# Attention stage walked by pairs of edge groups, and a group's denominators from one product with all its one-hots

### What is the reference?

```python
def _L0_gnn_ref(x, edge_index, W, att):           # N 6250, E 200000, D 128, H 4, C 32
    xh = (x @ W).reshape(-1, H, C)
    xi, xj = xh[dst], xh[src]
    alpha = (xi * a_i).sum(-1) + (xj * a_j).sum(-1)
    alpha = jax.nn.leaky_relu(alpha, 0.2)
    amax = jax.ops.segment_max(alpha, dst, num_segments=N)
    ex = jnp.exp(alpha - amax[dst])
    denom = jax.ops.segment_sum(ex, dst, num_segments=N)
    msg = xj * (ex / (denom[dst] + 1e-16))[..., None]
    return jax.ops.segment_sum(msg, dst, num_segments=N).reshape(-1, H * C)
...
x = _layernorm(x + _L0_gnn_ref(...))
x = _layernorm(x + _L1_gnn_ref(...))              # three message-passing layers over the same edges
```

### What does the change do?

Every stage of the attention loop that can do so now handles two groups in one instruction or one wait; `count` gives 2, and 1 for the last group and for extra windows. The denominators of a group come from one product of all 16 (tile, head) exponentials with all 128 one-hot columns; VectorE then keeps each tile's own block (`gat_own`), and sums the blocks (`gat_den4`, which was a ScalarE copy). The engines' orders are written out anew. Stages not shown (`pen`, `ma`, `r1`, `mid`, `r2`, `rhs`, `al0` to `al3`) are paired as `hi` is; `mx`, `mxs`, `mnew`, `dd`, `mkeep`, `tt`, `acc` stay one group each, and `e8s` runs once for each group behind one wait.

```diff
-        den4 = sb("den4", [H, 2, W])
-        al = sb("al", [P, 2, 4, T * H])
+        den4 = sb("den4", [T * H, 2, W])
+        den16 = selw[0:T * H, 0:2, :]
+        al = sb("al", [P, 4, 2, T * H])
...
-        rep4 = sb("rep4", [H, P])
+        rep4 = sb("rep4", [T * H, P])
...
+            def gat_exp(k0, off, done=gat):
+                n, b = count(k0, off, done), off % 4
+                act.wait_ge(done["dd"], 2 * k0 + (2 * off + 2 * n))
+                nc.scalar.activation(ee[:, b:b + n, :], dd[:, b:b + n, :], ACT.Exp).then_inc(done["ee"], n)
                 if reached(k0, off, 2, done):
+                    act.wait_ge(done["den"], k0 + off)
+                    act.wait_ge(done["R"], k0 + off)
+                act.wait_ge(done["al"][3], k0 + (off + n))
+                weights = al[:, 3, 0:n, :]
+                nc.scalar.activation(PP[3][:, 0:n * GE].rearrange("p (s c) -> p s c", c=C),
+                                     weights.rearrange("p j s -> p (j s)").unsqueeze(2).to_broadcast([P, n * T * H, C]),
+                                     ACT.Exp).then_inc(done["ex"], n)
+                nc.scalar.activation(ex4[:, 0:n, :], weights, ACT.Exp).then_inc(done["ex4"], n)
...
-            v.tensor_scalar(rep4[:, :], blkF[0:H, :], pF[0:H, 0:1], None, ALU.is_equal).then_inc(prep, 1)
+            v.tensor_scalar(rep4[:, :], blkF[0:T * H, :], pF[0:T * H, 2:3], None, ALU.is_equal).then_inc(prep, 1)
...
             def gat_selT(k0, off, done=gat):
+                n, b = count(k0, off, done), off % 4
                 if reached(k0, off, 4, done):
-                    dve.wait_ge(done["e8"], k0 + (off - 3))
-                    dve.wait_ge(done["pen"], k0 + (off - 3))
-                dve.wait_ge(*done["offsets"](0, k0, off))
-                make_selT(k0, off, selT16, P, pF[:, 1:2], done["selT"])
+                    dve.wait_ge(done["e8"], k0 + (off - 2))
+                    dve.wait_ge(done["pen"], k0 + (off - 2))
+                if b == 0:
+                    dve.wait_ge(*done["offsets"](0, k0, off))
+                v.tensor_scalar(selT16[:, b:b + n, :], relbc16[:, off % U:off % U + n, :], pF[:, 1:2], None,
+                                ALU.is_equal).then_inc(done["selT"], n)
             def gat_sel(k0, off, done=gat):
+                n, u = count(k0, off, done), off % U
                 if reached(k0, off, U, done):
-                    dve.wait_ge(done["nd"], k0 + (off - U + 1))
-                make_sel(k0, off, done["sel"])
+                    dve.wait_ge(done["nd"], k0 + (off - U + 2))
+                rel8 = rel_all[:, bass.ds(k0 * T + off * T, n * T)].unsqueeze(2).to_broadcast([P, n * T, W])
+                v.tensor_tensor(sel[:, u:u + n, :].rearrange("p j (t n) -> p (j t) n", t=T),
+                                iotaF[:, 0:W].unsqueeze(1).to_broadcast([P, n * T, W]), rel8,
+                                ALU.is_equal).then_inc(done["sel"], n)
...
             def gat_hi(k0, off, done=gat):
-                dve.wait_ge(done["ma"], k0 + (off + 1))
-                v.tensor_copy(sm16[:, off % 4, 0, :], sm[:, off % 4, 0, :]).then_inc(done["hi"], 1)
+                n, m, parts, parts16 = tops(k0, off, done)
+                dve.wait_ge(done["ma"], k0 + (off + n))
+                v.tensor_copy(parts16[:, :, 0, :], parts[:, :, 0, :]).then_inc(done["hi"], n)
...
             def gat_R(k0, off, done=gat):
-                dve.wait_ge(done["ex"], k0 + (off + 1))
+                n, u = count(k0, off, done), off % U
+                dve.wait_ge(done["ex"], k0 + (off + n))
                 if reached(k0, off, 2, done):
-                    dve.wait_ge(done["nd"], k0 + (off - 1))
-                v.tensor_tensor(R[:, off % 2, :].rearrange("p (t c) -> p t c", t=T), Grows[:, off % U, :, 0:D],
-                                PS[6 + off % 2][:, :].rearrange("p (t c) -> p t c", t=T), ALU.mult).then_inc(done["R"], 1)
+                    dve.wait_ge(done["nd"], k0 + off)
+                v.tensor_tensor(R[:, 0:n, :].rearrange("p j (t c) -> p (j t) c", t=T),
+                                Gtiles[:, T * u:T * u + n * T, 0:D],
+                                PP[3][:, 0:n * GE].rearrange("p (t c) -> p t c", c=D), ALU.mult).then_inc(done["R"], n)
+            def gat_own(k0, off, done=gat):
+                n = count(k0, off, done)
+                dve.wait_ge(done["den"], k0 + (off + n))
+                v.tensor_tensor(den16[:, 0:n, :].rearrange("h j (t c) -> h j t c", t=T),
+                                PP[2][0:T * H, :].rearrange("h (j c) -> h j c", j=2)[:, 0:n, 2 * W:2 * W + T * W]
+                                .rearrange("h j (t c) -> h j t c", t=T),
+                                dn[0:T * H, 0:T].unsqueeze(1).unsqueeze(3).to_broadcast([T * H, n, T, W]),
+                                ALU.mult).then_inc(done["own"], n)
+            def gat_den4(k0, off, done=gat):
+                n = count(k0, off, done)
+                dve.wait_ge(done["own"], k0 + (off + n))
+                if reached(k0, off, 2, done):
+                    dve.wait_ge(done["nd"], k0 + off)
+                v.tensor_reduce(den4[:, 0:n, :], den16[:, 0:n, :].rearrange("h j (t c) -> h j c t", t=T),
+                                mybir.AxisListType.X, ALU.add).then_inc(done["den4"], n)
...
-            gat_order = ((1, gat_mx), (2, gat_e8s), (2, gat_mnew), (5, gat_tt), (1, gat_mxs), (2, gat_al0), (0,
-                gat_selT),
-                         (1, gat_ma), (2, gat_dd), (2, gat_al1), (1, gat_hi), (2, gat_mkeep), (2, gat_al2), (1, gat_r1),
-                         (0, gat_sel), (2, gat_al3), (1, gat_mid), (5, gat_acc), (1, gat_r2), (3, gat_R), (1, gat_rhs))
             def gat_step(k0, off, stop=U):
-                for lag, stage in gat_order:
-                    if reached(k0, off, lag) and off - lag < stop:
-                        stage(k0, off - lag)
+                new, last, older = off < stop, reached(k0, off, 2) and off - 2 < stop, reached(k0, off, 4) and off - 4 < stop
+                p, q = off - 2, off - 4
+                second = last and p + 1 < stop
+                if second:
+                    gat_mx(k0, p + 1)
+                if last:
+                    gat_mxs(k0, p)
+                if second:
+                    gat_mxs(k0, p + 1)
+                if new:
+                    gat_selT(k0, off)
+                if last:
+                    gat_ma(k0, p)
+                if older:
+                    gat_R(k0, q)
+                    gat_own(k0, q)
+                if last:
+                    gat_hi(k0, p)
+                if older:
+                    gat_den4(k0, q)
+                if new:
+                    gat_sel(k0, off)
+                if last:
+                    gat_r1(k0, p)
+                    gat_mid(k0, p)
+                    gat_r2(k0, p)
+                    gat_rhs(k0, p)
+                if new:
+                    gat_mx(k0, off)
+                if last:
+                    gat_e8s(k0, p)
+                    gat_mnew(k0, p)
+                    gat_al0(k0, p)
+                    gat_dd(k0, p)
+                    gat_al1(k0, p)
+                    gat_mkeep(k0, p)
+                    gat_al2(k0, p)
+                if second:
+                    gat_mnew(k0, p + 1)
+                if last:
+                    gat_al3(k0, p)
+                if second:
+                    gat_dd(k0, p + 1)
+                    gat_mkeep(k0, p + 1)
+                if older:
+                    gat_tt(k0, q)
+                    gat_acc(k0, q)
+                    if q + 1 < stop:
+                        gat_tt(k0, q + 1)
+                        gat_acc(k0, q + 1)
...
             def gat_e8(k0, off, done=gat):
-                b = off % 2
+                n, b = count(k0, off, done), off % 4
                 if reached(k0, off, 2, done):
-                    pe.wait_ge(done["mkept"], k0 + (off - 1))
-                    pe.wait_ge(done["e8s"], k0 + (off - 1))
-                pe.wait_ge(done["selT"], k0 + (off + 1))
-                pe.wait_ge(done["rhs"], k0 + (off + 1))
-                for t in range(T):
-                    mm(PS[2 + b][:, S * 2 * H * t:S * 2 * H * t + S * 2 * H], selT16[:, off % 4, P * t:P * t + P],
-                       rhs16[:, b, :, :].rearrange("p s c -> p (s c)"), start=True, stop=True)
-                pe.wait_ge(done["dg"], k0 + (off + 1))
-                for s in range(S):
-                    i = mm(PS[2 + b][:, P:P + W], headrep[:, :], dg[:, b, s, :], start=(s == 0), stop=(s == S - 1))
-                i.then_inc(done["e8"], 1)
+                    pe.wait_ge(done["mkept"], k0 + off)
+                    pe.wait_ge(done["e8s"], k0 + off)
+                pe.wait_ge(done["selT"], k0 + (off + n))
+                pe.wait_ge(done["rhs"], k0 + (off + n))
+                for j in range(n):
+                    for t in range(T):
```

(187 more changed lines are left out.)

32 lines of the change are left out of this document (10 added, 22 removed).

### What did one profiled run look like?

One profiled execution on the slowest core, in us unless ns is written; L12 is line 12 of the kernel. 1 busy time (PEld: TensorE's weight loads), 2 busy tenths in 40 slices (PEclk: granted clock), 3 DMA queues, 4 the chain that ended last, 5 costly groups with the idle time before them and its releaser, 6 DMA issues.

```text
span 8167.2 us, 109596 instructions
## 1 busy us (share of the span) xinstructions
PE 6197.7 (76%) x26411; PEld 4481.5 (55%) x26412; DVE 5442.7 (67%) x17043; ACT 998.8 (12%) x3142; POOL 5969.6 (73%) x6318
## 2 busy tenths in 40 slices
PE   6888888888777777777777777777777777777777
PEld 5777777777545445444444454444544454455445
DVE  6888888888666666666666666666666666666666
ACT  3333333333300000000010000000001000000001
POOL 6777777777477777777757777777776777777775
PEclk6555555555666665666666656666667666666666
DMA  6444444444333333333343333333334333333333
GB/s 164 130 130 132 130 130 130 130 130 123 105 112 111 113 110 113 110 113 111 109 119 113 110 113 113 110 113 110 113 102 126 111 113 110 113 113 110 113 110 101
DMA packets 388865, 953.69 MB, mean 117 GB/s; under 512 B 118848, under 2 KB 165872, under 8 KB 388308
## 3 DMA queue, kind: packets, MB, share of 16 engines
q0 software_dynamic: 300288, 820.39, 34.7%
q1 hardware_dynamic: 81956, 127.65, 5.4%
q10 hardware_dynamic: 6356, 3.20, 0.2%
HBM read 919.67 MB, written 31.13 MB: 116 GB/s over the span
## 4 chain that ended last, share of the span: by engine, by line
POOL 65%; issue 23%; PE 4%; DVE 3%; DMA 2%; POOLq 1%; DVEq 1%; ACT 0%; ACTq 0%
POOL G L736 65%; DMA G<-gat_rows,idx 2%; PE ps L1762 1%; PE ps L1724 1%; POOLq L731 0%; DVE weighted L1256 0%; PE ps L1814 0%; PE ps L1815 0%; PE ps L1867 0%; PE ps L1759 0%; PE ps L1751 0%; DVEq L1108 0%; POOLq L734 0%; ACTq L801 0%; DMA gat_rows<-ring 0%
## 5 line engine op out<-in xcount | busy, mean ns | idle before, releaser
L736 POOL DMA_INDIRECT G<-mp_rows,idx x4692 | 4439.7, 946 | 1568.4 <-issue 1426.5
L1867 PE MATMUL ps<-selw,G 128*128 128x32 f32 x9384 | 1868.2, 370 | 1333.5 <-DVE selw L1536 1333.5
L1867 PEld LDWEIGHTS ps<-selw,G 128*128 128x128 f32 x9384 | 1806.9, 295 | 1456.2 <-issue 1435.2
L1855 PE MATMUL ps<-weighted,ring 128*128 128x512 f32 x2346 | 2128.3, 1062 | 8.3 <-DVE weighted L1474 8.3
L1509 DVE TENSOR_TENSOR pen<-ps,G 128x1024 f32<-128x1024 f32 x588 | 718.2, 1221 | 2071.2 <-issue 1674.0
L736 POOL DMA_INDIRECT G<-gat_rows,idx x1564 | 1488.9, 952 | 492.9 <-issue 455.8
L1855 PEld LDWEIGHTS ps<-weighted,ring 128*128 128x128 f32 x2346 | 705.1, 330 | 608.3 <-issue 598.8
L949 ACT ACTIVATE gate<-logit,params 128x8 f32<-128x8 f32 x588 | 176.9, 301 | 5639.4 <-DVE logit L1524 5639.4
L1762 PE MATMUL ps<-sel,weighted 128*128 128x32 f32 x3128 | 748.9, 404 | 0.0
L1474 DVE TENSOR_TENSOR weighted<-ps,dhc 128x1024 f32<-128x1024 f32 x588 | 711.6, 1210 | 43.2 <-PE ps L1844 40.7
L1515 DVE SCALAR_TENSOR_TENSOR pen<-pen,ps 128x1024 f32<-128x1024 f32 x588 | 716.5, 1219 | 3.4 <-issue 3.1
(11 more groups left out here) (203 smaller groups left out, 5757.0 us busy)
## 6 DMA issues: line engine op xcount, KB each, us to landing
G<-mp_rows,idx POOLq DMA_INDIRECT x4692
ring<-rel_dst SPq DMA_DIRECT2D x98, 512.0 KB
ring<-rel_dst_tiles SPq DMA_DIRECT2D x288, 128.0 KB
G<-gat_rows,idx POOLq DMA_INDIRECT x1564
mp_rows<-acc SPq DMA_DIRECT2D x36, 512.0 KB, 3.0
gat_rows<-ring SPq DMA_DIRECT2D x16, 384.0 KB, 4.3
ring<-in_x SPq DMA_DIRECT2D x48, 64.0 KB, 1.8
out<-ring SPq DMA_DIRECT2D x12, 256.0 KB, 2.3
```

Source lines behind the costliest of these rows:

```text
L736: pool.indirect_dma_start(out=Grows[:, u, t, :], out_offset=None, in_=table, in_offset=bass.IndirectOffsetOnAxis(ap=columns(stage, off)[:, ...
L1855: i = mm(PP[off // 2 % 2][:, GE * j:GE * j + GE], ownT[:, off % U + j, :], spread[:, b + j, :], start=True, stop=True)
L1867: i = mm(PS[4 + off // 2 % 2][:, W * j:W * j + W], Grows[:, off % U + j, t, 0:D], selw[:, b + j, W * t:W * t + W], start=(t == 0), stop=(t ...
```

### How fast was the old version?

| what | us |
|---|---|
| median of 3 runs | 8164.55 (8163.97 to 8165.89) |
| profiled execution, own time / span | 8168.96 / 8167.2 |
| GpSimd busy | 5969.6 (73%) |
| TensorE matmul busy / weight loads | 6197.7 (76%) / 4481.5 (55%) |
| VectorE busy | 5442.7 (67%) |
| ScalarE busy | 998.8 (12%) |
| chain that ended last: GpSimd gathers / "issue" | 65% / 23% of the span |

### Faster or slower?

Change in run time: +6.9%.

| | before | changed |
|---|---|---|
| median of 8 runs, us | 8164.41 (8163.59 to 8165.89) | 8726.42 (8723.85 to 8729.51) |
| profiled span, us | 8167.2 | 8723.6 |
| attention stage, first to last gather issued, us | 65.6 to 2029.7 = 1964.1 | 65.6 to 2572.2 = 2506.6 |
| last attention gather to first message-passing gather, us | 120.1 | 138.1 |
| all three message-passing layers, first to last gather issued, us | 5972.7 | 5968.4 |

The ratio is 1.0689, 95% interval 1.0677 to 1.0700: 562 us slower. The loss is all in the attention stage: 542.5 us in its loop, 18.0 behind it, and nothing in the three layers after it. Per pair of groups (1564 gathers, 8 to a pair, 195.5 pairs) the loop went from 1964.1 / 195.5 = 10.05 us to 12.82 us.

A forecast was written before the change was run, and what follows sets the result against it. The prediction took a serial VectorE-TensorE ring as the bound: 4.6 + 5.4 + 1.1 = 11.1 us per pair against 10.04 of gathers, about 200 us over 196 pairs, hence 8,360 us. It predicted 8,350 us, range 8,158 to 8,480.

The forecast's parts named there:

- e8: Not a run: TensorE stage of the attention loop, after VectorE's rhs; with rep and nd 2.7 us per group.
- GpSimd sets the pace before, and no gather gets cheaper: Attention stage: gathers of 0.952 us fill GpSimd, 10.04 us per pair; none removed or made cheaper, so little can be won.
- A ring closes between the two engines: Attention pair loop: VectorE's next step waits on TensorE, which waits on VectorE's rhs; a serial ring of 11.1 us.
- The prediction's half clock: Attention stage: TensorE was assumed to keep the half clock it has in the kernel before.
- Where the ring closes: After e8 and nd, TensorE transposes the next second group (sjT, 1.1 us), on which VectorE's next step waits.
- The ring's size: Attention loop, per pair: VectorE 4.6, TensorE 5.4 and transposes 1.1, sum 11.1 us against 10.04 of gathers.
- VectorE's part: VectorE from maximum to rhs: maximum 0.75, selT 0.65, small instructions 2.0, R 1.2; 4.6 us per pair.
- the small instructions: VectorE's part of the ring: some dozen at 0.1 to 0.2 us, more for own, den4 and sel; about 2.0.
- TensorE's part: TensorE's rep, nd and e8 in the ring: 2.7 us for one group, 5.4 for two.
- the closing leg: End of the ring: TensorE's transposes of the next second group, 1.1 us, before VectorE's next step.
- the predicted 200: Attention loop: ring 1.0 us over the gathers' 10.04 for each of 196 pairs, about 200 us.
- The way to the other side: More VectorE overlap or higher TensorE clock: ring under 10.04 us, about 8,160 us; within 0.2% 0.23, faster 0.07.

### Why the prediction had the direction right and the size wrong

**The main cause.** The changed kernel is 562 us slower (8726.4 against 8164.4) because its attention loop no longer fits under GpSimd's gathers. Eight gathers take 10.05 us; the changed loop takes 12.82 us per pair, over 195.5 pairs 542 us more. Two things make it up. First, VectorE and TensorE wait for each other in a closed ring of 11.78 us per pair (TensorE's e8, rep and nd 5.07; VectorE's tt and acc 1.59; VectorE from its maximum to rhs 5.12): (11.78 - 10.05) x 195.5 = 338 us. Second, VectorE stands still for 4.3 to 4.8 us at each turn of the loop, once in four pairs: the 204 us left of the 542, or 4.3 us at each of some 48 turns; read directly, a step with a turn took 16.48 us and one without 11.81. With the ring taken apart by order (and 14 register values loaded at a turn in place of 12, which made the gap at a turn 6.9 us instead of 4.5) the kernel took 8492.5 us; with the code moved by 40 more instructions and nothing else changed, 8604.0; with both, 8352.7; and with both and 16 values loaded, 8251.6.

**GpSimd sets the pace before, and no gather gets cheaper: right.** The prediction took 10.04 us per pair as the floor. The three layers behind the stage kept their time (5972.7 and 5968.4 us), and no run got under the time before.

**A ring closes between the two engines: right.** With the same stages in another order (transposes of both groups first, tt and acc a step later) the kernel took 234 us less, and an ordinary step 10.17 us instead of 11.81. Neither engine was full: 8.7 us of VectorE's work and 8.0 of TensorE's per pair of 12.82. The prediction's half clock held too (granted 0.50 before, 0.51 after, the lower of its two levels, 1.2 GHz).

**Where the ring closes: wrong.** The prediction let it close through the second group's transposes, 1.1 us behind nd, on which VectorE's next maximum was to wait. In the trace VectorE is busy at that point with tt and acc of two groups, each waiting for the one before: 1.59 us from the end of nd to the next maximum, and the transposes end 0.68 us earlier. With the transposes alone moved out of the ring the kernel took 8712.8 us, 14 less; had the ring closed through them, it would have been 1.1 us for each of 196 pairs, 215 less.

**The ring's size: 11.1 predicted, 11.78 measured.** VectorE's part was put at 4.6 us and took 5.12. The term that was too small in it is that of the small instructions, put at about 2.0 us: in the step read from the trace they took 3.0, and 0.84 of that were `gat_own` and `gat_den4` of the new denominators (the wide ones took a little less than predicted). With the old denominators back the kernel took 8574.9 us, 152 less or 0.78 per pair. TensorE's part was put at 5.4 and took 5.07; the closing leg at 1.1 and took 1.59. So the size came out of errors both ways. The ring by itself makes 338 us instead of the predicted 200, about 8,500 us: just outside the range.

**The turn of the loop: missing from the sum.** This is the step that failed most: the prediction added up one step's instructions, and had no term for what happens once in four steps, which cost 204 us. The kernel before has a gap there too (1.70 us in its trace), hidden under the gathers. In the changed kernel it is about 4.5 us (4.3 to 4.8) and lies on the ring, so all of it counts. About 2.7 us of it is code being loaded again: the changed kernel moves 96 packets of instructions between 600 and 1,600 us, the kernel before none; with 40 instructions more in front, and nothing else changed, the packets are gone, the gap is 1.8 us, and the time falls by 122 us. The loop had become shorter (316 instructions, before 351) and began earlier in the program (at instruction 302, before 325). So this part of the loss comes from where the code lay, and says nothing against handling groups by pairs. The Trainium skill, "Runtime: NRT & Kernel Launch", section "Instruction fetch mechanics", says that instructions come in blocks of 256, two of which an engine like VectorE holds, and that a branch to a block outside them waits for a transfer. The runs agree with it: loops of 316 to 351 instructions that begin at instruction 325, 332 or 342 of the built program moved no code between 600 and 1,600 us, and loops of 300 to 320 that begin at 292, 294 or 302 did, as if a block's edge lay between 302 and 325, so that the latter reached into a third block. Where the edge is was not measured by itself.

**The way to the other side: did not come.** The prediction gave a chance to a ring under 10.04 us, by more overlap on VectorE or a higher clock of TensorE. VectorE's part took 5.12 us, more than predicted, and with TensorE busy 250 of 400 us instead of 333 its granted clock stayed at 0.51.

### What carries over to other kernels?

When another engine sets the pace, a rewrite of the engines under it can win nothing and can lose: before making steps bigger, follow the ring from each engine's first wait through the other's fixed order and back, with the serial tail of small dependent instructions in it, and see whether it still fits under the pace. Larger steps in lockstep put what was slack on the path: the turn of the loop cost nothing before and some 200 us after, 122 of them for where its code lay. Look at the instruction queue in the DMA rows of both kernels: packets there inside a steady loop can mean, as here, that its place in the program costs time, and instructions in front of it are a cheap test.

### What did the runs show of the hardware?

- VectorE's loop of 316 instructions idled 4.3 to 4.8 us at its turn when it began at instruction 302, and 1.75 to 1.78 us when it began at 342; about 5 packets of instructions a turn against none.
- A load of 16 register values from one row of SBUF took 1.10 us, of 12 values 0.85 us, of 14 values 3.17 us. The three also begin at different places (8, 4 and 6 words ahead of a multiple of 8); whether number or place matters was not tried. With 16 values in place of 14, and nothing else changed, the kernel took 8251.6 us instead of 8352.7.
- In the changed kernel, between 600 and 1,600 us, most gathers after a wait of GpSimd for a buffer (77 of 84) took more than 1.2 us, up to 1.39, where the others took 0.94 to 1.05. The cause is open.
